# Linear attention: two V heads projected and convolved ahead of the block inversion, the other V heads and Z in it

## The diff under test

The order of the jobs and the PSUM pair of most of them change, and with them the lists of TensorE, ScalarE, VectorE and GpSimd. Q2 is projected between the second and third `KK` product. V0 and V1 are projected around the first two `KQ` products and convolved by VectorE ahead of `invert`. Z0, Z1, V2, V3, Z2 and Z3 are projected in that order after the `KQ` products. V2 and V3 are convolved after `invert`, both ahead of `turn_blocks`. On ScalarE the copies of level 5 for chunk 0 come after the last `store_v`. On GpSimd the power that makes `ROOT` goes from after its part of the inversion to before the scaling of Q. No arithmetic is added or taken away.

```diff
@@ -1420,9 +1420,9 @@
 
 K_, Q_, V_, Z_ = range(4)
 PAIR_OF = {("K", 0): 0, ("K", 1): 3, ("K", 2): 2, ("K", 3): 0, ("Q", 0): 1, ("Q", 1): 2,
-           ("KK", 0): 0, ("KK", 1): 1, ("KK", 2): 0, ("KK", 3): 1, ("Q", 2): 2, ("Q", 3): 0,
-           ("KQ", 0): 1, ("KQ", 1): 2, ("KQ", 2): 0, ("KQ", 3): 1, ("Z", 0): 2, ("Z", 1): 0, ("Z", 2): 1, ("Z", 3): 2,
-           ("V", 0): 0, ("V", 1): 1, ("V", 2): 2, ("VT", 0): 0, ("V", 3): 1, ("VT", 1): 0, ("VT", 2): 2, ("VT", 3): 1}
+           ("KK", 0): 0, ("KK", 1): 1, ("Q", 2): 2, ("KK", 2): 0, ("KK", 3): 1, ("Q", 3): 2, ("V", 0): 0,
+           ("KQ", 0): 1, ("KQ", 1): 2, ("V", 1): 0, ("KQ", 2): 1, ("KQ", 3): 2, ("Z", 0): 1, ("Z", 1): 2, ("VT", 0): 0, ("V", 2): 1,
+           ("VT", 1): 0, ("V", 3): 2, ("Z", 2): 0, ("Z", 3): 0, ("VT", 2): 1, ("VT", 3): 2}
 JOBS = list(PAIR_OF)
 PAIRS = 4
 MINUS_GAIN, ROOT, EPS_Q = range(3)
@@ -1780,29 +1780,34 @@
                     pe.wait_ge(conv_ready, conv_units(r, "K", 1))
                     project(r, "Q", 0, k_pair_sums(r, 0))
                     project(r, "Q", 1, k_pair_sums(r, 2))
-                    for i in range(NPAIR):
-                        products(r, "KK", i)
+                    products(r, "KK", 0)
+                    products(r, "KK", 1)
                     project(r, "Q", 2)
+                    products(r, "KK", 2)
+                    products(r, "KK", 3)
                     project(r, "Q", 3)
                     sums(r, 0, q_sq, q_sum, h_.ps_sum[1])
                     sums(r, 1, q_sq, q_sum, h_.ps_sum[1])
-                    for i in range(NPAIR):
-                        products(r, "KQ", i)
+                    project(r, "V", 0)
+                    products(r, "KQ", 0)
+                    products(r, "KQ", 1)
+                    project(r, "V", 1)
+                    products(r, "KQ", 2)
+                    products(r, "KQ", 3)
                     project_z(r, 0, q_head_sums(r, 2))
                     project_z(r, 1, q_head_sums(r, 3))
+                    turn_v(r, 0)
+                    project(r, "V", 2)
+                    turn_v(r, 1)
+                    project(r, "V", 3)
                     project_z(r, 2)
                     project_z(r, 3)
-                    for h in range(3):
-                        project(r, "V", h)
-                    turn_v(r, 0)
-                    project(r, "V", 3)
-                    turn_v(r, 1)
+                    turn_v(r, 2)
+                    turn_v(r, 3)
                     level5_turned(r, 0)
-                    turn_v(r, 2)
                     level5(r, 0)
-                    turn_v(r, 3)
-                    for h in range(1, QH):
-                        wait_read(r, "VT", h)
+                    for kind, i in (("Z", 3), ("VT", 2), ("VT", 3)):
+                        wait_read(r, kind, i)
                     pe.wait_ge(eps_ready, r + 1)
 
                     level6_turned(r, 0)
@@ -1970,28 +1975,30 @@
                     silu(r, "Q", 1, q_silu)
                     square(r, Q_, 1, q_silu, q_sq)
                     last_tap(r, "Q", 2)
+                    silu(r, "Q", 2, q_silu)
                     last_tap(r, "Q", 3)
-                    silu(r, "Q", 2, q_silu)
                     square(r, Q_, 2, q_silu, q_sq)
+                    last_tap(r, "V", 0)
                     silu(r, "Q", 3, q_silu)
                     square(r, Q_, 3, q_silu, q_sq)
-                    for i in range(NPAIR):
-                        store_z(r, i)
-                    last_tap(r, "V", 0)
+                    silu(r, "V", 0, v_silu)
                     last_tap(r, "V", 1)
-                    silu(r, "V", 0, v_silu)
+                    store_z(r, 0)
+                    silu(r, "V", 1, v_silu)
+                    store_z(r, 1)
+                    store_v(r, 0)
                     last_tap(r, "V", 2)
-                    store_v(r, 0)
-                    silu(r, "V", 1, v_silu)
+                    store_v(r, 1)
                     last_tap(r, "V", 3)
-                    store_v(r, 1)
+                    store_z(r, 2)
+                    store_z(r, 3)
                     silu(r, "V", 2, v_silu)
-                    copy_y5(r, 0)
                     store_v(r, 2)
-                    copy_xt10(r, 0)
                     silu(r, "V", 3, v_silu)
                     act.preload_act_table_set(EXP_LN_SET)
                     store_v(r, 3)
+                    copy_y5(r, 0)
+                    copy_xt10(r, 0)
                     copy_y6(r, 0)
                     for ch in range(TB):
                         if ch:
@@ -2054,6 +2061,8 @@
                         pool.tensor_tensor(h_.vx[:, two, :, :], h_.de[:, two, 0, :].rearrange("p k (h c) -> p k h c", h=QH),
                                            h_.sc[:, MINUS_GAIN, two, :].unsqueeze(3).broadcast_to([P, 2, QH, P]),
                                            ALU.mult).then_inc(dec2_ready, 1)
+                    pool.tensor_tensor(h_.sc[:, ROOT, :, :].rearrange("p c h -> p (c h)"), h_.sk[:, :, :].rearrange("p c h -> p (c h)"),
+                                       h_.phalf[:, 0:1].broadcast_to([P, SYS]), ALU.pow).then_inc(root_ready, 1)
                     pool.wait_ge(into_in, (r + 1) * 16)
                     for ch in range(TB):
                         pair, count = job(r, "KQ", ch // 2)
@@ -2074,8 +2083,6 @@
                         pool.wait_ge(inv_pool, inverse)
                         pool.tensor_tensor(h_.xs[:, 0:m, m:SPLIT], h_.xs[:, 0:m, m:SPLIT], tmp, ALU.add).then_inc(inv_pool, 1)
                         inverse += 1
-                    pool.tensor_tensor(h_.sc[:, ROOT, :, :].rearrange("p c h -> p (c h)"), h_.sk[:, :, :].rearrange("p c h -> p (c h)"),
-                                       h_.phalf[:, 0:1].broadcast_to([P, SYS]), ALU.pow).then_inc(root_ready, 1)
                     for ch in range(TB):
                         n = r * TB + ch
                         if r + 1 < RUNS:
@@ -2219,19 +2226,21 @@
                     conv(r, "Q", 0)
                     k_gains(r)
                     conv(r, "Q", 1)
-                    for i in range(NPAIR):
-                        mask_k(r, i)
+                    mask_k(r, 0)
+                    mask_k(r, 1)
                     conv(r, "Q", 2)
+                    mask_k(r, 2)
+                    mask_k(r, 3)
                     conv(r, "Q", 3)
+                    conv(r, "V", 0)
                     for i in range(NPAIR):
                         mask_q(r, i)
+                    conv(r, "V", 1)
                     invert(r)
-                    conv(r, "V", 0)
+                    conv(r, "V", 2)
                     q_eps(r)
-                    conv(r, "V", 1)
-                    conv(r, "V", 2)
+                    conv(r, "V", 3)
                     turn_blocks(r)
-                    conv(r, "V", 3)
                     add_x01(r, 0)
                     for h in (2, 3):
                         n, count = job(r, "VT", h)
```

## The computation

```python
def _L1_attn_ref(x, Wqkv, Wz, Wb, Wa, conv_w, A_log, dt_bias, norm_w, Wout):
    qkv = jnp.einsum('bld,dc->blc', x, Wqkv)
    qkv = jnp.transpose(qkv, (0, 2, 1))
    qkv = jax.lax.conv_general_dilated(qkv, conv_w, window_strides=(1,), padding=[(K - 1, 0)], ...)
    qkv = jax.nn.silu(jnp.transpose(qkv, (0, 2, 1)))
    q, k, v = jnp.split(qkv, [KEY_DIM, 2 * KEY_DIM], axis=-1)
    z = jnp.einsum('bld,dv->blv', x, Wz)
...
    q = _l2norm(q.reshape(b, l, H, DK))
    k = _l2norm(k.reshape(b, l, H, DK))
...
    def step(M, inp):
        q_t, k_t, v_t, b_t, g_t = inp
        M = M * jnp.exp(g_t)[..., None, None]
        Mk = jnp.einsum('bhd,bhdv->bhv', k_t, M)
        M = M + jnp.einsum('bhd,bhv->bhdv', k_t, (v_t - Mk) * b_t[..., None])
        o_t = jnp.einsum('bhd,bhdv->bhv', q_t, M)
        return (M, o_t)
    _, out = jax.lax.scan(step, M0, (qs, ks_, vs, bs, gs))
    out = jnp.transpose(out, (1, 0, 2, 3))
    zg = z.reshape(b, l, H, DV)
    rms = jax.lax.rsqrt(jnp.mean(out * out, axis=-1, keepdims=True) + EPS)
...
```

## Where the time went without the edit

| what | value |
|---|---|
| median of three runs | 3447.89 us |
| profiled execution, its own time | 3443.91 us |
| its span | 3442.2 us |
| mean granted TensorE clock | 0.836 of full speed |
| TensorE matmul busy | 2717.4 us (79%) |
| VectorE busy | 1648.1 us (48%) |
| ScalarE busy | 1137.7 us (33%) |
| GpSimd busy | 872.4 us (25%) |

### One profiled run, no edit

One profiled execution on the slowest core, in us unless ns is written; L12 is line 12 of the kernel. 1 busy time (PEld: TensorE's weight loads), 2 busy tenths in 40 slices (PEclk: granted clock), 3 DMA queues, 4 the chain that ended last, 5 costly groups with the idle time before them and its releaser, 6 DMA issues. The chain is left out here.

```text
span 3442.2 us, 48530 instructions
## 1 busy us (share of the span) xinstructions
PE 2717.4 (79%) x16233; PEld 1826.5 (53%) x16234; DVE 1648.1 (48%) x3730; ACT 1137.7 (33%) x2817; POOL 872.4 (25%) x1107
## 2 busy tenths in 40 slices
PE   6276887651891788989889898898988987989976
PEld 3132332431561557657576576765757656655543
DVE  3298001563336274564745647456474564313326
ACT  3000664110000334434344343443434433653321
POOL 0300000047234141131411314113141231354430
PEclk9576999565555698989989898898998989999998
DMA  2996000020554110110101101011010101553322
GB/s 89 133 234 154 0 0 28 0 60 6 115 145 149 57 25 1 47 28 32 25 1 50 25 32 25 2 50 25 32 25 2 37 13 46 161 156 92 94 71 87
DMA packets 287134, 202.59 MB, mean 59 GB/s; under 512 B 126119, under 2 KB 256705, under 8 KB 286935
## 3 DMA queue, kind: packets, MB, share of 16 engines
q1 hardware_dynamic: 269338, 170.46, 19.3%
q0 software_dynamic: 14336, 23.26, 2.0%
q10 hardware_dynamic: 3264, 6.29, 1.6%
HBM read 129.34 MB, written 86.71 MB: 63 GB/s over the span
## 5 line engine op out<-in xcount | busy, mean ns | idle before, releaser
L1579 PE MATMUL h_pair<-xT,h_w 128*128 128x512 f32 x768 | 373.1, 631 | 23.7 <-DMA h_w<-in_L_attn_Wqkv 12.6
L2101 DVE SCALAR_TENSOR_TENSOR h_kq<-h_pair,l_taps,h_kq 128x1021 f32<-128x1021 f32 (+2 forms) x192 | 243.9, 1280 | 114.2 <-ACT h_kq L1860 109.5
L2085 POOL TENSOR_TENSOR h_temp<-h_temp,h_rms 128x512 f32<-128x512 f32 x64 | 66.5, 1040 | 865.2 <-ACT h_rms L1940 818.4
L1579 PEld LDWEIGHTS h_pair<-xT,h_w 128*128 128x128 f32 x768 | 148.5, 202 | 184.8 <-issue 169.9
L1647 PE MATMUL h_pair<-h_kq 128*128 128x128 f32 x1024 | 148.6, 316 | 44.4 <-ACT h_kq L1868 22.4
L1647 PEld LDWEIGHTS h_pair<-h_kq 128*128 128x128 f32 x1024 | 144.5, 230 | 46.3 <-issue 23.3
L482 PE MATMUL a_sc<-a_qs,a_ks 99*128 x384 | 105.9, 348 | 43.5 <-ACT x_tok L534 17.3
L2177 DVE SCALAR_TENSOR_TENSOR h_temp<-h_temp,l_gates,h_pair 128x128 f32<-128x128 f32 x224 | 62.9, 342 | 151.3 <-PE h_pair L1741 151.3
L2805 POOL DMA_INDIRECT m_y<-x_yo,x_dest x96 | 97.3, 1014 | 146.7 <-ACT x_yo L2876 129.0
L1764 PE MATMUL h_pair<-h_wo,h_temp 128*128 128x256 f32 x512 | 128.7, 395 | 6.2 <-ACT h_temp L1947 6.2
L2101 DVE SCALAR_TENSOR_TENSOR h_temp<-h_pair,l_taps,h_temp 128x1021 f32<-128x1021 f32 (+2 forms) x96 | 122.5, 1280 | 9.6 <-ACT h_temp L1860 7.3
(11 more groups left out here) (471 smaller groups left out, 6557.5 us busy)
## 6 DMA issues: line engine op xcount, KB each, us to landing
h_de<-l_into SPq DMA_DIRECT2D x8, 2048.0 KB, 7.6
m_x<-a_zero SPq DMA_DIRECT2D x1, 13824.0 KB
x_xg<-m_x SPq DMA_DIRECT2D x48, 288.0 KB, 2.8
m_y<-a_zero SPq DMA_DIRECT2D x1, 12288.0 KB
c_rows<-m_y SPq DMA_DIRECT2D x16, 768.0 KB, 4.3
o_rows<-m_y SPq DMA_DIRECT2D x16, 512.0 KB, 4.3
qk_parts<-a_parts SPq DMA_DIRECT2D x16, 384.0 KB, 3.5
a_qs<-qk_parts SPq DMA_DIRECT2D x12, 512.0 KB, 53.9
```

The source lines that it names most:

```text
L1579: mm = pe.matmul(to[:, a:a + 512], h_.w[:, ty, c, h * DK:(h + 1) * DK], core.xT[:, c, b * T + a:b * T + a + 512], start=(c == 0), stop=(c ...
L2085: pool.tensor_tensor(h_.og, h_.og, spread(h_.rms[:, :], [P, QH, P]), ALU.mult).then_inc(og_ready, 1)
L2101: step = v.scalar_tensor_tensor(out=to[:, d:T], in0=h_.pair[n][:, 0:T - d], scalar=tap(r, ty, h, k), in1=to[:, d:T], op0=ALU.mult, op1=ALU ...
```

## Measured

Faster: a run takes 1.6% less time than it did.

The changed kernel takes 3394.06 us (median of four executions, 3390.94 to 3397.74) against 3447.95 us for the kernel before (3445.12 to 3448.64). The ratio is 0.9844, with a 95% interval of 0.9832 to 0.9857: faster by 53.9 us, 1.6%. The profiled execution took 3395.12 us, its span is 3393.4 us, 48.8 us shorter than before, and its mean granted clock 0.845.

A forecast was written before the change was run, and what follows sets the result against it. VectorE was taken to set the pace up to the inversion's end, V3's chain behind it. The stretch behind falls from 31.9 to 18.8 us, less 4.7: 8.4 us a run, 67 in all, giving 3381 us (3352 to 3420).

The forecast's parts named there:

- the stretch behind the inversion: From the inversion's end to the state products: two convolutions fewer on VectorE, shrinking it from 31.9 to 18.8 us.
- the transposes wait: VectorE's block transposes behind the inversion: may now wait a little for the inverse's read-back, an estimated 0 to 1 us.
- the start of the inversion: VectorE ahead of the inversion: two convolutions (7.8 us) added, some 3 us of gaps filled, inversion ending about 4.7 us later.
- SiLU of Q3 standing behind V0's tap: ScalarE's list ahead of the inversion: this queueing was the reason given why only some 3 us of gaps are filled.
- the power on GpSimd: End of GpSimd's inversion part: the 5.43 us power leaves it, said to be off the path.

## Looking back

### Why the prediction was right, and where its sum was off

The forecast was 3381 us (3352 to 3420), 8.4 us less in each of the eight runs of the linear attention. The kernel took 3394.06 us against 3447.95. Below, "gains" is the reciprocal that VectorE makes when the K sums are there, which the change does not touch, and "state products" are the first matmuls of the chunk loop that use the state. From the gains to the state products a run became 6.6 us shorter, of which 0.6 was given back in the loop.

**The main cause, as forecast: the stretch behind the inversion.** The forecast had it shrink from 31.9 to 18.8 us; it shrank from 32.0 to 19.6 (means of eight runs). Before, VectorE had four convolutions of 3.9 us and the transposes (3.75) to do there, V3 came last, and its SiLU, turn and store held the chunk loop. Now two convolutions are left, they run while the inverse goes to DRAM and back, and the transposes wait only 0.24 us for it, in the forecast 0 to 1 us. Convolving V3 ahead of the transposes in the kernel before, without moving V0 and V1, gave 3447.01 us, no gain (ratio 1.0009). The changed kernel with the transposes put back ahead of V3, and the first levels of block 0 back among V2 and V3, took 3449.71 us (ratio 1.0020), with a 3.91 us wait for the inverse and V3 starting 11.7 us behind the inversion instead of 3.9. Of these two halves only both together win.

**The step that was mis-sized: the start of the inversion.** Two convolutions, 7.8 us, go ahead of it; the forecast let some 3 us of VectorE's gaps be filled and had the inversion start and end 4.7 us later. It starts 7.5 us later in the mean (6.9 in six of the eight runs; in the other two V0's projection ran at a lower granted clock), so only some 1 us was filled: one set of waits was traded for another. The forecast named one cause for the gaps that would stay, SiLU of Q3 standing behind V0's tap in ScalarE's list. That wait is real: the first Q products on TensorE stood idle 2.15 us for this SiLU. But with the SiLU ahead of the tap the kernel took 3390.62 us, not to be told from the changed kernel (ratios to the kernel before 0.9845 and 0.9844), and the inversion started only 0.6 us earlier than in a run of the changed kernel with an equally slow V0 projection. Then V1's projection waited 1.58 us for V0's convolution instead, since V1 is projected into the PSUM pair that V0 holds until it is convolved. So the missing gain is a chain of handoffs and not one of them. The third Q product stands behind V1's projection in TensorE's list: in one run V1's projection started at 2084.32 us, and the third mask could start only at 2089.74, after 3.88 us of idle VectorE. The Trainium skill, page "PSUM — Partial Sum Buffer", section "Engine vs sequencer instructions", says that matmuls start and complete in program order, and the trace agrees: V1's projection stands between the second and the third product as in the list.

**Not in the forecast: the inversion itself.** It got 1.7 us shorter (24.8 to 23.1), which took back part of that miss. Before, its second and third instruction on VectorE ran beside GpSimd's last scalings of Q (six instructions of some 1.2 us, to 2116.70) and took 1.2 us each:

```profile
2109.29 7.41 POOL L2062 TENSOR_TENSOR h_kq<-h_kq,h_de 128x512 f32<-128x512 f32 x6 [0.39 <-PE h_pair L1647]
2114.33 1.21 DVE L2150 TENSOR_TENSOR h_xs<-h_xs,h_tmp_v 128x31 f32<-128x31 f32 x1
2115.57 1.20 DVE L2146 TENSOR_TENSOR h_tmp_v<-h_vs,h_xs 128x60 f32<-128x60 f32 x1
2116.81 0.22 DVE L2150 TENSOR_TENSOR h_xs<-h_xs,h_tmp_v 128x60 f32<-128x60 f32 x1
```

In the changed kernel V1's convolution lies between the last mask and the inversion, the scaling is over, and the same two instructions take 0.21 and 0.22 us:

```profile
2096.84 0.21 DVE L2157 TENSOR_TENSOR h_xs<-h_xs,h_tmp_v 128x31 f32<-128x31 f32 x1
2097.09 0.22 DVE L2153 TENSOR_TENSOR h_tmp_v<-h_vs,h_xs 128x60 f32<-128x60 f32 x1
```

The Trainium skill, page "SBUF — State Buffer", section "Who interferes with whom", says that a VectorE instruction with two SBUF inputs and a GpSimd instruction that reads SBUF contend, and that the shared ports are an exclusive lock. These instructions have two SBUF inputs, and beside the scalings the trace agrees: 1.2 us is the length of one scaling. The two instructions save 2.0 us. In seven of the eight runs of the changed kernel 0.6 us is lost again: with the power gone from the end of its part, GpSimd makes the first decay rows of the next run (`h_trig`) while VectorE still inverts, and one VectorE instruction takes 1.00 us instead of 0.36.

```profile
2112.81 1.16 POOL L2041 TENSOR_TENSOR h_trig<-tri,l_gates 128x512 f32<-128x512 f32 x1
2113.11 1.00 DVE L2153 TENSOR_TENSOR h_tmp_v<-h_vs,h_xs 128x120 f32<-128x120 f32 x1
```

In the eighth run GpSimd has no such rows to make, and the long instruction is not there. But the power itself, 5.43 us on GpSimd with both operands in SBUF, held nobody up: before, it ran from 2134.64 to 2140.07, and the VectorE instructions of the inversion beside it took 0.17 to 0.25 us each, in all eight runs. There the measurement differs from the page's rule, and the measurement decides.

```profile
2134.64 5.43 POOL L2077 TENSOR_TENSOR h_sc<-h_sk,h_phalf 128x32 f32<-128x32 f32 x1
2135.11 0.24 DVE L2146 TENSOR_TENSOR h_tmp_v<-h_vs,h_xs 128x80 f32<-128x80 f32 x1
```

**A statement that was true and hid a condition: the power on GpSimd.** The forecast gave its move no weight: the 5.4 us leave the end of GpSimd's inversion part, off the path. In its new place it is off the path. But V0 is now turned and stored under the inversion, and the store needs the power's result. With the power left at its old place the changed kernel took 3503.58 us (ratio 1.0173): ScalarE's store of V0 waited 15.84 us for it in one run, and the state products came 13.8 us later. The move is a condition of the gain: without it 109 us are lost, twice what the change wins.

**Q2's place.** The forecast had no term of its own for it. Q2 alone put between the K products of the kernel before gave 10 us (3433.82 us, ratio 0.9970). The changed kernel without it took 34 us more (3428.52 against 3394.06 us): the inversion then started 48.3 us behind the gains instead of 43.1, because V0's projection waited for Q3's convolution on their common PSUM pair and ran slower (5.50 us instead of 3.68). In the run looked at the wait for that pair was 1.20 us. How much of the 34 us belongs to the pair, which had to be chosen anew for the undo, and how much to Q2's place, was not separated.

### What to carry to other kernels

When a chain of transfers starts at the end of a serial block, count what the pacing engine has to do behind it: as much as covers the transfer may stay, the rest goes ahead, and what depends on the transfer comes last. A job moved forward takes its inputs with it: look at every operand of its last consumer (here a 5.4 us power on another engine), and at everything that stands behind that consumer in its engine's list. Work put into an engine's gaps fills them only if its own handoffs don't open new ones; add up the waits of the new order link by link before gaps are counted as filled.

### What the runs showed of the hardware

The projection of V0 stands right behind 32 matmuls of one column each, TensorE's sums of squares. In the sixth run of the changed kernel it took 3.68 us, with a granted clock of 1.00. In the kernel with SiLU of Q3 ahead it took 5.38 us; the windows below are of that kernel (columns: busy time of TensorE, its weight loads, VectorE, ScalarE, GpSimd, then the granted clock, DMA share and GB/s).

```profile
2275.10:2279.90 4.80, 4.80 (x37) 4.08 (x35) 2.13 (x2) 2.17 (x2) 0.00 (x0) 1.00 0.46 116
2279.90:2285.30 5.40, 5.40 (x12) 2.38 (x12) 1.72 (x2) 1.06 (x2) 0.00 (x0) 0.68 0.61 94
2285.30:2295.10 9.80, 8.21 (x51) 6.11 (x50) 6.11 (x5) 4.06 (x4) 4.98 (x4) 1.00 0.18 54
```

The clock was 1.00 (2.4 GHz) during the sums, 0.68 on average over the projection, so part of it at 1.2 GHz, and 1.00 again behind it. The same dip stands in the fifth run of the changed kernel: V0's projection took 5.26 us at a granted clock of 0.70, the wait before V0's convolution is 4.78 us instead of 3.09 in the sixth, and the inversion starts 1.7 us later (44.2 against 42.5 us behind the gains). So the same list of instructions has two lengths by this dip alone, 1.7 us a run, as much as some of the terms of the forecast. The dip came in two of the eight runs of the changed kernel's profile, and in all eight with SiLU of Q3 ahead. The sums stand ahead of the projection with the dip and without it, so that they cause it is not shown. Two kernels can differ by such dips alone, so runs are best compared where the projection took the same time.
